# Windowed attention in a five-stage kernel: scores, masks and exponentials of a pair of heads one head ahead, division woven into the next turn

## The chip, the cores and the metric

One NeuronCore of a Trainium2 chip. TensorE (PE), VectorE (DVE), ScalarE (ACT), GpSimd (POOL) and SyncE (SP) each run their own list of instructions in order and meet at semaphores. The metric is the device time of one execution in microseconds; lower is better.

## The reference

The program is an audio tower of two layers on 32 sequences of 512 rows of width 128: a token layer whose output has 256 rows a sequence, windowed attention, a mixture of 32 experts, and then a delta rule and 64 experts. Only the windowed attention is touched. For each sequence it computes, on the normalised activations `h` (and the result is added to the activations):

```
q = (h @ W_q).reshape(Bx, Tx, H, C)            # 8 heads of 64
k = (h @ W_k).reshape(Bx, Tx, H, C)
v = (h @ W_v).reshape(Bx, Tx, H, C)
q = _rms_norm(q, q_norm_w)
k = _rms_norm(k, k_norm_w)
q, k = rope(q), rope(k)
sw_mask = (j <= i) & (j > i - WIN)             # WIN = 128
logits = einsum('bthc,bshc->bhts', q, k) / sqrt(C)
attn = softmax(where(sw_mask, logits, -inf))
out = einsum('bhts,bshc->bthc', attn, v) @ W_o
```

All in float32.

## The kernel before

`windowed_attention` is one stage between two barriers of all engines. It goes over the 32 sequences in a software pipeline. `all_turns` calls, on every engine, `turn(b, a, n, o)` with four sequences at different stages of their way: `b` is in its attention, `a` (one later) has its queries, keys and values projected, rotated and turned, `n` (two later) is normalised, and `o` (one earlier) has its outputs divided, turned and projected. A sequence has 256 rows, that is two tiles of 128.

What each engine does in a turn, and in which order, is written out: a loop over ten steps `s`, with tables of step numbers (`PRODUCTS_AT`, `COPIES_AT`, `ROTARY_AT`, `TURN_QK_AT`, `COPY_QK_AT`) that say after which head a piece of the other sequences' work stands. Nothing but this order and the semaphores sets the time of anything: each engine takes its next instruction when the semaphores that it waits for are there.

The steps, by their functions:

- `score` (TensorE, lines 1276 and 1278) makes the scores of two heads, into two banks of PSUM that all pairs share. It waits until the four masks of the pair before have read the banks.
- `mask_scores` (VectorE, lines 1478 and 1482), for each head: adds the window's mask, takes the maximum (two instructions, of 128 and 256 columns, each followed by one that reads the maximum) and makes the exponential's bias. It writes `masked`, which has two buffers for each parity of the sequence, and so waits for the exponentials of two heads before. Head 0 waits also for `root`, the query norms' inverse.
- `raise_scores` (ScalarE, line 1382) takes the exponentials, `turn_probs` (TensorE, 1287) transposes them into bank 1, `copy_probsT` (ScalarE, 1391) copies them out, and `sum_values` (TensorE, 1297) multiplies by the values, into banks 2 and 3 (head 7: bank 1), with the sum of the exponentials as a 65th column.
- `divide` (VectorE, 1490 and 1494): three reciprocals of these sums and three products, when all eight heads are done. `turn_outputs` (TensorE, 1307), `copy_oT` (ScalarE, 1396), `project_out` (TensorE, 1316) and `add_out` (VectorE, 1500) follow.
- `project` (TensorE, 1242) makes six products of 512 columns; the first two go into banks 2 and 3 of the sequence two before, and wait for its division. `square_or_copy` (ScalarE, 1360 and 1366), `rotate` (VectorE, 1452 to 1458: three products and a sum of squares), `add_rotated` (GpSimd, 1182), `inverse_norms` (GpSimd, 1190 and 1194: a sum and a power) and `scale_keys` (VectorE, 1467: the keys times `root`, two instructions with both inputs in SBUF) follow, then `turn_qk` (TensorE, 1261) and `copy_qkT` (ScalarE, 1373).
- `statistics`, `normalize`, `turn_hn`, `copy_hnT` do the layer norm of `n` (lines 1427 to 1436, 1221, 1353), with `inverse_deviation` on GpSimd (1172, 1175).

In a step, TensorE transposes the exponentials of head s-1 and then sums the values of head s-2:

```
if b is not None and 1 <= s <= H1:
    turn_probs(b, s - 1)
if b is not None and s >= 2:
    sum_values(b, s - 2)
```

Of the kernel before, what the change touches and what calls it, by code (L numbers as in the profile page):

```python
# [998 lines left out]
def windowed_attention(nc, dram, keep):  # L999

    sems = []
    with ExitStack() as ctx:
# [38 lines left out]
        masked = two("masked", [P, 2, 3 * P])  # L1041
# [39 lines left out]
        PRODUCTS_AT = (0, 0, 2, 3, 4, 5)  # L1081
        COPIES_AT = (0, 1, 3, 4, 5, 5)
# [3 lines left out]
        ROTARY_AT = (1, 2, 4, 6)  # L1086

        TURNED = ((0, 1, 2), (1, 0, 3), (0, 0, 1), (1, 1, 3))
        TURN_QK_AT = (7, 8, 8, 9)
        COPY_QK_AT = (7, 8, 9, 9)  # L1090
        STATISTICS, ADD_OUT, NORM, SCALE_KEYS, TURN_HN = 0, 2, 3, 5, 6
        STEPS = H1 + 2
# [21 lines left out]
        with nc.Block() as block:  # L1114
# [98 lines left out]
            def _(pe):  # L1213
# [11 lines left out]
                def project(i, n):  # L1225
# [4 lines left out]
                    if n < 2 and i >= 2:  # L1230

                        pe.wait_ge(o_ready, DIVISIONS * (i - 1))
# [87 lines left out]
                def turn(b, a, n, o):  # L1320
                    for s in range(STEPS):
                        if b is not None and s % 2 == 0 and s < H1:
                            score(b, s // 2)
                        if o is not None and s == 0:
                            turn_outputs(o, 0)
                        if b is not None and 1 <= s <= H1:
                            turn_probs(b, s - 1)
                        if b is not None and s >= 2:
                            sum_values(b, s - 2)
                        if a is not None:  # L1330
                            for i, at in enumerate(PRODUCTS_AT):
                                if at == s:
                                    project(a, i)
                        if o is not None and s == 0:
                            turn_outputs(o, 1)
                        if o is not None and s == 1:
                            project_out(o)
                        if n is not None and s == TURN_HN:
                            turn_hn(n)
                        if a is not None:  # L1340
                            for i, at in enumerate(TURN_QK_AT):
                                if at == s:
                                    turn_qk(a, i)
# [6 lines left out]
            def _(act):  # L1350
# [48 lines left out]
                def turn(b, a, n, o):  # L1399
                    for s in range(STEPS):  # L1400
                        if o is not None and s < PT:
                            copy_oT(o, s)
# [20 lines left out]
            def _(dve):  # L1423
# [80 lines left out]
                def turn(b, a, n, o):  # L1504
# [15 lines left out]
                    if b is not None:  # L1520
                        divide(b)
# [2033 lines left out]
```

## Time and profile before

| | |
|---|---|
| median of 3 runs | 4324.72 us (4324.46 to 4328.07) |
| the profiled execution | 4330.14 us, of which the span is 4328.4 us |
| busy share: PE, DVE, ACT, POOL | 74%, 60%, 37%, 49% |
| granted clock of TensorE, mean over the span | 0.84 |
| the stage of windowed attention | 1238 to 2140 us of the span |
| in it: busy PE, DVE, ACT, POOL | 767, 574, 561, 388 us |
| mean granted clock in it | 0.96 |

A time in the trace is counted from the span's start. Busy time is the union of what an engine has under way; a matmul's end is modelled, and neighbours overlap by some 0.1 us, so that the distance from start to start says more of what an instruction costs than its duration. What stands in brackets behind a row is the idle time before it and what ended it. A matmul in float32 goes through TensorE in several passes, and the passes are counted (x4 for two matmuls, for instance). The granted clock is 1 at 2.4 GHz and 0.5 at 1.2 GHz.

### The profile page before, as it was taken

What the parts mean: (1) busy time and instruction counts of PE and PEld (TensorE: products, weight loads), DVE (VectorE), ACT (ScalarE), POOL (GpSimd) and SP (SyncE); (2) the same over time, 40 slices, a digit from 0 to 9 for tenths busy, and PEclk for the clock granted to TensorE, in tenths of its full rate; (3) what the DMA queues carried; (4) which work ended last, traced back from release to release, by engine and by line L of the source; (5) the groups of instructions that cost most, each with busy time, mean ns of one, the idle gap of its engine ahead of it and who ended that gap; (6) DMA issues with size and microseconds to landing.
All of it is one profiled execution on the core that took longest, in us unless ns stands there. A gap on an engine that the chain in (4) does not pass through costs nothing. (4 is left out here: it accounts for less than half of the span.)

```text
span 4328.4 us, 70491 instructions
## 1 busy us (share of the span) xinstructions
PE 3216.9 (74%) x23803; PEld 2551.7 (59%) x23804; DVE 2596.7 (60%) x7588; ACT 1594.8 (37%) x3152; POOL 2137.2 (49%) x2266
## 2 busy tenths in 40 slices
PE   5499999999968888888641367548777775999960
PEld 4377777777736666666531245436666664988860
DVE  5566767666646666666447951156767776355542
ACT  3144444444336666666410122112222221454430
POOL 0355666656344444444320027611476767766666
PEclk6599999999979999999755567769888886999985
DMA  5100100000063000000012024410011104666662
GB/s 156 35 20 18 23 18 19 21 18 23 4 262 139 1 1 1 1 1 1 6 42 79 0 46 90 93 53 1 15 35 33 35 31 122 216 209 205 203 188 58
DMA packets 230375, 273.12 MB, mean 63 GB/s; under 512 B 44138, under 2 KB 155626, under 8 KB 229994
## 3 DMA queue, kind: packets, MB, share of 16 engines
q1 hardware_dynamic: 184618, 206.62, 15.0%
q0 software_dynamic: 45440, 62.34, 6.5%
q8 instruction: 191, 3.13, 0.3%
q14 instruction: 126, 1.03, 0.1%
HBM read 129.17 MB, written 139.49 MB: 62 GB/s over the span
## 5 line engine op out<-in xcount | busy, mean ns | idle before, releaser
L2650 POOL DMA_INDIRECT pair_rows<-f_n,f_slots x384 | 378.9, 987 | 160.2 <-issue 108.8
L2662 POOL DMA_INDIRECT f_gath<-done_rows,f_slots x384 | 362.5, 944 | 173.6 <-issue 115.5
L418 POOL DMA_INDIRECT t_q_top<-q_rows,t_top_col x256 | 290.0, 1133 | 98.3 <-issue 71.1
L1182 POOL TENSOR_TENSOR w_qk<-w_t 128x512 f32<-128x512 f32 x128 | 162.7, 1271 | 325.3 <-DVE w_t L1456 325.3
L1382 ACT ACTIVATE w_probs<-w_masked,w_bias,w_root 128x128 f32<-128x128 f32 (+1 forms) x512 | 252.5, 542 | 103.8 <-DVE w_bias L1482 103.8
L572 PEld LDWEIGHTS t_sums<-t_v,t_probsT 128*102 128x102 f32 x2048 | 221.8, 178 | 42.6 <-issue 36.1
L733 ACT COPY t_probsT<-t_turned 128x408 f32<-128x408 f32 x256 | 126.9, 496 | 311.2 <-PE t_turned L559 311.2
L2740 PE MATMUL f_bank<-d_mid,d_inv 128*128 128x128 f32 x768 | 179.0, 331 | 71.9 <-ACT d_mid L2979 71.9
L572 PE MATMUL t_sums<-t_v,t_probsT 128*102 128x17 f32 x2048 | 222.2, 242 | 4.6 <-ACT t_probsT L733 4.0
L1478 DVE CUSTOM_DVE_ANT_0 w_masked<-w_bank,w_win_mask 128x128 f32<-128x128 f32 (+1 forms) x512 | 160.7, 352 | 105.5 <-PE w_bank L1278 105.5
L3402 DVE COPY f_hidT<-f_bank 64x512 f32<-64x512 f32 x160 | 109.3, 683 | 177.5 <-PE f_bank L2911 176.2
L1297 PE MATMUL w_bank<-w_v,w_probsT 128*128 128x65 f32 x1536 | 207.5, 273 | 0.0
L3148 DVE TENSOR_TENSOR d_inv<-d_inv,f_bank 128x512 f32<-128x512 f32 x160 | 105.8, 681 | 162.8 <-PE f_bank L2743 162.7
L2733 PE MATMUL f_bank<-d_inv,d_g_low 128*128 128x128 f32 x768 | 131.7, 320 | 93.4 <-DVE d_inv L3148 64.4
L1297 PEld LDWEIGHTS w_bank<-w_v,w_probsT 128*128 128x128 f32 x1536 | 200.9, 199 | 0.1
L726 ACT ACTIVATE t_probs<-t_score,t_low 102x512 f32<-102x512 f32 x256 | 164.3, 689 | 83.7 <-DVE t_low L858 83.6
L2740 PEld LDWEIGHTS f_bank<-d_mid,d_inv 128*128 128x128 f32 x768 | 137.6, 230 | 92.4 <-ACT d_mid L2979 92.4
L1194 POOL TENSOR_TENSOR w_root<-w_root,w_half_neg 128x16 f32<-128x16 f32 x64 | 186.2, 2910 | 5.0
L1287 PE MATMUL w_bank<-keep_ident,w_probs 128*128 128x128 f32 x768 | 141.8, 295 | 62.1 <-ACT w_probs L1382 62.0
L2919 PE MATMUL f_bank<-f_w,f_hidT 64*128 x1280 | 183.6, 285 | 0.9 <-DVE f_hidT L3402 0.9
L2733 PEld LDWEIGHTS f_bank<-d_inv,d_g_low 128*128 128x128 f32 x768 | 112.4, 220 | 117.9 <-DVE d_inv L3148 85.2
L1287 PEld LDWEIGHTS w_bank<-keep_ident,w_probs 128*128 128x128 f32 x768 | 82.5, 143 | 161.5 <-ACT w_probs L1382 149.6
(437 smaller groups left out, 9061.8 us busy)
## 6 DMA issues: line engine op xcount, KB each, us to landing
pair_rows<-w_zeros SPq DMA_DIRECT2D x80, 512.0 KB, 6.6
f_xg<-pair_rows SPq DMA_DIRECT2D x160, 256.0 KB
done_rows<-f_yg SPq DMA_DIRECT2D x160, 256.0 KB
q_xT<-in_xT SPq DMA_DIRECT2D x32, 256.0 KB, 2.8
q_rows<-q_q SPq DMA_DIRECT2D x32, 256.0 KB, 2.8
t_xT<-in_xT SPq DMA_DIRECT2D x32, 256.0 KB, 2.7
t_x<-in_x SPq DMA_DIRECT2D x32, 256.0 KB, 2.9
sum<-r_zeros SPq DMA_DIRECT2D x16, 512.0 KB, 6.0
```

The source lines that it names most:

```text
L418: pool.indirect_dma_start(out=q_top[u][0:TOP, h * HD0:(h + 1) * HD0], out_offset=None, in_=dram["q_rows"], in_offset=bass.IndirectOffsetOn ...
L572: ins = nc.tensor.matmul(sums_bank[u][0:TOP, h * (HD0 + 1):(h + 1) * (HD0 + 1)], probsT[:, m % 2, t, :], v1[u][:, t, h, :], start=(t == 0) ...
L726: nc.scalar.activation(probs[0:TOP, m, :], score_bank[m % HALF_HEADS][0:TOP, :], ACT.Exp, bias=low[i % 2][0:TOP, h:h + 1], scale=-1.0).the ...
L1194: nc.gpsimd.tensor_tensor(root[u][:, :, w, :], root[u][:, :, w, :], half_neg[:, 0:PT * H1].rearrange("p (t h) -> p t h", t=PT), ALU.pow)\
L1287: ins = nc.tensor.transpose(bank[u][1][:, j * P:(j + 1) * P], probs[u][:, h % 2, j * P:(j + 1) * P], keep.ident[:, :])
L1297: ins = nc.tensor.matmul(dst, probsT[u][:, h % 2, j * P:(j + 1) * P], v_sb[u][:, kt, h, :], start=(kt == 0), stop=(j != 1))
L1382: nc.scalar.activation(probs[u][:, h % 2, cols], masked[u][:, h % 2, cols], ACT.Exp, bias=bias[u][:, h, t:t + 1], scale=root[u][:, t, 0, h ...
L2650: pool.indirect_dma_start(out=keep.pair_rows[c], out_offset=bass.IndirectOffsetOnAxis(ap=slots[:, t * TOP_K + k:t * TOP_K + k + 1], axis=0 ...
L2662: pool.indirect_dma_start(out=gath[t % GATHERED][:, k, :], out_offset=None, in_=keep.done_rows[c], in_offset=bass.IndirectOffsetOnAxis(ap= ...
L2733: ins = nc.tensor.matmul(ps_mid(u)[:, t * P:(t + 1) * P], g_low[u][q][:, t, l - 1, :], inv[u][q][:, t, 0, :], start=True, stop=True)
L2740: ins = nc.tensor.matmul(ps_inv[u][:, lo:lo + P], inv[u][q][:, t, 1, :], mid[:, u, t, :], start=True, stop=True)
L2919: ins = nc.tensor.matmul(ps_y[:, j * D:(j + 1) * D], hidT[n % 2][:, j * P:(j + 1) * P], w2[:, :, :].rearrange("p e d -> p (e d)")[:, bass. ...
```

## The change

The loops over steps and their tables go, on TensorE, ScalarE and VectorE, and each turn is written out. The work and its instructions stay the same; GpSimd's order stays too. What changes:

- `masked` becomes one tensor with four buffers, used by head modulo four, for both parities. The mask of a head waits for the exponentials of four heads before.
- VectorE does the masks of heads 2 and 3, 4 and 5, 6 and 7 in pairs, with rotations 1, 2 and 3 behind them. Rotation 3 now stands behind the last mask, and `scale_keys` directly behind rotation 2.
- ScalarE takes the exponentials of head h+1 behind the copy of head h.
- TensorE sums the values of head h behind the transposes of the same head h, with at most one or two pieces of other work between. The last `sum_values` stands behind the last `turn_qk`, and `project_out` behind S1 (the scores of heads 2 and 3) and the transposes of head 1.
- `divide` is split: `invert_sums` and three `divide(o, part)`. They stand at the head of the next turn: the reciprocals, part 0, the first mask, parts 1 and 2, the second mask. The first two `project` wait for parts 0 and 1 each.

The diff, cut to its core:

```
-        masked = two("masked", [P, 2, 3 * P])
+        masked = sb("masked", [P, 4, 3 * P])
...
-                        pe.wait_ge(o_ready, DIVISIONS * (i - 1))
+                        pe.wait_ge(o_ready, DIVISIONS * (i - 2) + n + 1)
...
-                        nc.scalar.activation(probs[u][:, h % 2, cols], masked[u][:, h % 2, cols], ACT.Exp,
+                        nc.scalar.activation(probs[u][:, h % 2, cols], masked[:, h % 4, cols], ACT.Exp,
...
-                    if h >= 2:
-                        dve.wait_ge(probs_ready, 2 * (H1 * i + h - 1))
+                    if H1 * i + h >= 4:
+                        dve.wait_ge(probs_ready, 2 * (H1 * i + h - 3))
...
-                def divide(i):
-                    u = i % 2
+                def invert_sums(i):
                     dve.wait_ge(o_done, H1 * (i + 1))
-                    for values, inverse, _, _ in o_parts(u):
+                    for values, inverse, _, _ in o_parts(i % 2):
                         nc.vector.reciprocal(inverse, values[:, :, HD1]).then_inc(scale_ready, 1)
...
+                def divide(i, part):
+                    values, inverse, dst, heads = o_parts(i % 2)[part]
+                    dve.wait_ge(scale_ready, DIVISIONS * i + part + 1)
```

The new turns, with the `if` lines left out; b, a, n and o as above:

```
TensorE: score(b, 0); project(a, 0); project(a, 1); turn_outputs(o, 0); turn_probs(b, 0);
  turn_outputs(o, 1); sum_values(b, 0); score(b, 1); turn_probs(b, 1); project_out(o);
  project(a, 2); sum_values(b, 1); turn_probs(b, 2); project(a, 3); sum_values(b, 2);
  score(b, 2); turn_probs(b, 3); project(a, 4); sum_values(b, 3); turn_probs(b, 4);
  project(a, 5); sum_values(b, 4); score(b, 3); turn_probs(b, 5); turn_hn(n);
  sum_values(b, 5); turn_probs(b, 6); turn_qk(a, 0); sum_values(b, 6); turn_probs(b, 7);
  turn_qk(a, 1); turn_qk(a, 2); turn_qk(a, 3); sum_values(b, 7)
ScalarE: raise_scores(b, 0); square_or_copy(a, 0); square_or_copy(a, 1); copy_oT(o, 0);
  copy_probsT(b, 0); raise_scores(b, 1); copy_oT(o, 1); copy_probsT(b, 1); raise_scores(b, 2);
  square_or_copy(a, 2); copy_probsT(b, 2); raise_scores(b, 3); square_or_copy(a, 3);
  copy_probsT(b, 3); raise_scores(b, 4); square_or_copy(a, 4); copy_probsT(b, 4);
  raise_scores(b, 5); square_or_copy(a, 5); copy_probsT(b, 5); raise_scores(b, 6);
  copy_hnT(n); copy_probsT(b, 6); raise_scores(b, 7); copy_qkT(a, 0); copy_probsT(b, 7);
  copy_qkT(a, 1); copy_qkT(a, 2); copy_qkT(a, 3)
VectorE: invert_sums(o); divide(o, 0); mask_scores(b, 0); divide(o, 1); divide(o, 2);
  mask_scores(b, 1); statistics(n); rotate(a, 0); mask_scores(b, 2); mask_scores(b, 3);
  rotate(a, 1); add_out(o); normalize(n); mask_scores(b, 4); mask_scores(b, 5);
  rotate(a, 2); scale_keys(a); mask_scores(b, 6); mask_scores(b, 7); rotate(a, 3)
```

How the instructions stand, at three places. First TensorE, at the end of a turn. `w_hn` is the transpose of the normalised rows, `w_probs` that of the exponentials, `w_v,w_probsT` the sum over values, `w_qk` the transposes of queries and keys (four to a piece), `w_qkT` the next turn's scores. Before:

```order
L1287 MATMUL w_bank<-keep_ident,w_probs 128x128 x3
L1297 MATMUL w_bank<-w_v,w_probsT 128x65 x3
L1221 MATMUL w_bank<-keep_ident,w_hn 128x128 x2
L1287 MATMUL w_bank<-keep_ident,w_probs 128x128 x3
L1297 MATMUL w_bank<-w_v,w_probsT 128x65 x3
L1261 MATMUL w_bank<-keep_ident,w_qk 128x128 x4
L1287 MATMUL w_bank<-keep_ident,w_probs 128x128 x3
L1297 MATMUL w_bank<-w_v,w_probsT 128x65 x3
L1261 MATMUL w_bank<-keep_ident,w_qk 128x128 x8
L1297 MATMUL w_bank<-w_v,w_probsT 128x65 x3
L1261 MATMUL w_bank<-keep_ident,w_qk 128x128 x4
L1276 MATMUL w_bank<-w_qkT 128x128 x2
```

The same place after the change (a line here is 8 lower, and on VectorE 54 to 56 higher, since the file has changed):

```order
L1279 MATMUL w_bank<-keep_ident,w_probs 128x128 x3
L1213 MATMUL w_bank<-keep_ident,w_hn 128x128 x2
L1289 MATMUL w_bank<-w_v,w_probsT 128x65 x3
L1279 MATMUL w_bank<-keep_ident,w_probs 128x128 x3
L1253 MATMUL w_bank<-keep_ident,w_qk 128x128 x4
L1289 MATMUL w_bank<-w_v,w_probsT 128x65 x3
L1279 MATMUL w_bank<-keep_ident,w_probs 128x128 x3
L1253 MATMUL w_bank<-keep_ident,w_qk 128x128 x12
L1289 MATMUL w_bank<-w_v,w_probsT 128x65 x3
L1268 MATMUL w_bank<-w_qkT 128x128 x2
```

Before, the sum over values behind a transpose is that of the head before; now it is that of the same head, and the last sum stands between the last transpose of keys and the next scores.

Second VectorE, from the last mask of a turn to the next turn's first. Before:

```order
L1482 SCALAR_TENSOR_TENSOR w_bias<-w_top,w_root 128x2
L1490 RECIPROCAL w_scale<-w_bank 128x7 x2
L1490 RECIPROCAL w_scale<-w_bank 128x2
L1494 TENSOR_TENSOR w_o<-w_bank,w_scale 128x448 x2
L1494 TENSOR_TENSOR w_o<-w_bank,w_scale 128x2x64
L1478 ISA w_masked,w_top<-w_bank,w_win_mask 128x128
```

After:

```order
L1513 TENSOR_REDUCE w_sum_sq<-w_squares 128x8
L1544 RECIPROCAL w_scale<-w_bank 128x7 x2
L1544 RECIPROCAL w_scale<-w_bank 128x2
L1550 TENSOR_TENSOR w_o<-w_bank,w_scale 128x448
L1533 ISA w_masked,w_top<-w_bank,w_win_mask 128x128
L1533 ISA w_top 128x1
L1533 ISA w_masked,w_top<-w_bank,w_win_mask 128x256
L1533 ISA w_top 128x1
L1537 SCALAR_TENSOR_TENSOR w_bias<-w_top,w_root 128x2
L1550 TENSOR_TENSOR w_o<-w_bank,w_scale 128x448
L1550 TENSOR_TENSOR w_o<-w_bank,w_scale 128x2x64
```

The last rotation has come ahead of the reciprocals, and a whole mask stands between the first and second division.

Third VectorE, around the scaling of the keys (`w_qk<-w_qk,w_root`). Before:

```order
L1458 TENSOR_REDUCE w_sum_sq<-w_squares 128x8
L1478 ISA w_masked,w_top<-w_bank,w_win_mask 128x128
L1478 ISA w_top 128x1
L1478 ISA w_masked,w_top<-w_bank,w_win_mask 128x256
L1478 ISA w_top 128x1
L1482 SCALAR_TENSOR_TENSOR w_bias<-w_top,w_root 128x2
L1467 TENSOR_TENSOR w_qk<-w_qk,w_root 128x512 x2
L1478 ISA w_masked,w_top<-w_bank,w_win_mask 128x128
```

After:

```order
L1507 TENSOR_TENSOR w_t<-w_bank,w_cos_w 128x512
L1509 TENSOR_TENSOR w_t<-w_bank,w_sin_w 128x8x32
L1511 TENSOR_TENSOR w_t<-w_bank,w_sin_w 128x8x32
L1513 TENSOR_REDUCE w_sum_sq<-w_squares 128x8
L1522 TENSOR_TENSOR w_qk<-w_qk,w_root 128x512 x2
L1533 ISA w_masked,w_top<-w_bank,w_win_mask 128x128
```

The mask that stood between the third rotation (number 2) and the scaling has moved ahead of the rotation.

## Rows read from the trace of the kernel before

**Rows 1.** Busy time by stretch (windows): stretch, length, PE, PEld, DVE, ACT, POOL, clock, DMA.

```profile
1238.00:2140.00 902.00, 767.16 (x5056) 549.23 (x5056) 574.48 (x2267) 560.51 (x1184) 387.90 (x318) 0.96 0.11 46
```

**Rows 2.** Timeline of TensorE over one turn: start, length, line, what, count, [idle before].

```profile
1602.55 0.49 PE L1276 MATMUL w_bank<-w_qkT 64*128 64x128 f32 x4 [0.93 <-DVE w_top L1478]
...
1603.78 0.55 PE L1287 MATMUL w_bank<-keep_ident,w_probs 128*128 128x128 f32 x3 [0.31 <-ACT w_probs L1382]
...
1605.99 0.55 PE L1287 MATMUL w_bank<-keep_ident,w_probs 128*128 128x128 f32 x3 [0.76 <-ACT w_probs L1382]
...
1608.38 0.55 PE L1287 MATMUL w_bank<-keep_ident,w_probs 128*128 128x128 f32 x3 [0.78 <-ACT w_probs L1382]
...
1610.26 0.78 PE L1297 MATMUL w_bank<-w_v,w_probsT 128*128 128x65 f32 x6
1610.88 0.61 PE L1261 MATMUL w_bank<-keep_ident,w_qk 128*128 128x128 f32 x4
1612.16 0.49 PE L1276 MATMUL w_bank<-w_qkT 64*128 64x128 f32 x4 [0.67 <-ACT w_qkT L1373]
...
1613.02 0.66 PE L1307 MATMUL w_bank<-keep_ident,w_o 128*128 128x128 f32 x4
1613.51 1.88 PE L1242 MATMUL w_bank<-w_W_k,w_hnT 128*128 128x512 f32 x4
...
1615.66 0.49 PE L1287 MATMUL w_bank<-keep_ident,w_probs 128*128 128x128 f32 x3
1616.50 2.05 PE L1316 MATMUL w_bank<-w_W_o,w_oT 128*128 128x128 f32 x16 [0.35 <-ACT w_oT L1396]
...
1619.34 0.55 PE L1287 MATMUL w_bank<-keep_ident,w_probs 128*128 128x128 f32 x3
1619.72 0.78 PE L1297 MATMUL w_bank<-w_v,w_probsT 128*128 128x65 f32 x6
1620.34 1.08 PE L1242 MATMUL w_bank<-w_W_v,w_hnT 128*128 128x512 f32 x2
...
1629.30 0.49 PE L1276 MATMUL w_bank<-w_qkT 64*128 64x128 f32 x4 [0.94 <-DVE w_top L1478]
```

**Rows 3.** Timeline of VectorE: a rotation's start, division, masks, a bias.

```profile
1604.58 0.69 DVE L1452 TENSOR_TENSOR w_t<-w_bank,w_cos_w 128x512 f32<-128x512 f32 x1
...
1611.08 0.31 DVE L1490 RECIPROCAL w_scale<-w_bank 128x7 f32<-128x7 f32 x3 [3.77 <-PE w_bank L1297]
1611.32 1.35 DVE L1494 TENSOR_TENSOR w_o<-w_bank,w_scale 128x448 f32<-128x448 f32 x3
1613.12 0.29 DVE L1478 CUSTOM_DVE_ANT_0 w_masked<-w_bank,w_win_mask 128x128 f32<-128x128 f32 x1 [0.44 <-PE w_bank L1278]
...
1624.32 0.29 DVE L1478 CUSTOM_DVE_ANT_0 w_masked<-w_bank,w_win_mask 128x128 f32<-128x128 f32 x1 [0.59 <-PE w_bank L1278]
...
1625.00 0.16 DVE L1482 SCALAR_TENSOR_TENSOR w_bias<-w_top,w_root 128x2 f32<-128x2 f32 x1
```

**Rows 4.** Timeline of ScalarE: a copy and the exponentials of a head.

```profile
1619.92 0.48 ACT L1391 COPY w_probsT<-w_bank 128x384 f32<-128x384 f32 x1 [1.73 <-PE w_bank L1287]
1620.32 0.98 ACT L1382 ACTIVATE w_probs<-w_masked,w_bias,w_root 128x128 f32<-128x128 f32 x2
```

**Rows 5.** Timeline of GpSimd: the add behind that rotation, and a power.

```profile
1606.02 1.27 POOL L1182 TENSOR_TENSOR w_qk<-w_t 128x512 f32<-128x512 f32 x1 [3.32 <-DVE w_t L1456]
...
1623.15 2.91 POOL L1194 TENSOR_TENSOR w_root<-w_root,w_half_neg 128x16 f32<-128x16 f32 x1
```

**Rows 6.** The scaling of keys by its line: count, shortest/median/longest ns, first start.

```profile
L1467 DVE TENSOR_TENSOR w_qk<-w_qk,w_root x64: 677/679/1744, 1250.0 to 2095.1; 128x512 f32<-128x512 f32 x64
```

**Rows 7.** Timeline of GpSimd in the stage's first turn.

```profile
1249.95 1.26 POOL L1182 TENSOR_TENSOR w_qk<-w_t 128x512 f32<-128x512 f32 x1
```

**Rows 8.** Timeline of TensorE in the next turn.

```profile
1635.72 1.38 PE L1297 MATMUL w_bank<-w_v,w_probsT 128*128 128x65 f32 x6
...
1640.56 0.49 PE L1276 MATMUL w_bank<-w_qkT 64*128 64x128 f32 x4 [0.67 <-ACT w_qkT L1373]
```

More of the change, by code:

```diff
@@ L1320, in turn @@
                 def turn(b, a, n, o):
[L1321 to L1343, printed above, removed]
@@ new lines, in turn @@
+                    if b is not None:
+                        score(b, 0)
+                    if a is not None:
+                        project(a, 0)
+                        project(a, 1)
+                    if o is not None:
+                        turn_outputs(o, 0)
+                    if b is not None:
+                        turn_probs(b, 0)
+                    if o is not None:
+                        turn_outputs(o, 1)
+                    if b is not None:
+                        sum_values(b, 0)
+                        score(b, 1)
+                        turn_probs(b, 1)
@@ new lines, in turn @@
+                    if o is not None:
+                        project_out(o)
+                    if a is not None:
+                        project(a, 2)
+                    if b is not None:
+                        sum_values(b, 1)
+                        turn_probs(b, 2)
+                    if a is not None:
+                        project(a, 3)
+                    if b is not None:
+                        sum_values(b, 2)
+                        score(b, 2)
+                        turn_probs(b, 3)
@@ new lines, in turn @@
+                    if a is not None:
+                        project(a, 4)
+                    if b is not None:
+                        sum_values(b, 3)
+                        turn_probs(b, 4)
+                    if a is not None:
+                        project(a, 5)
+                    if b is not None:
+                        sum_values(b, 4)
+                        score(b, 3)
+                        turn_probs(b, 5)
+                    if n is not None:
+                        turn_hn(n)
@@ new lines, in turn @@
+                    if b is not None:
+                        sum_values(b, 5)
+                        turn_probs(b, 6)
+                    if a is not None:
+                        turn_qk(a, 0)
+                    if b is not None:
+                        sum_values(b, 6)
+                        turn_probs(b, 7)
+                    if a is not None:
+                        turn_qk(a, 1)
+                        turn_qk(a, 2)
+                        turn_qk(a, 3)
+                    if b is not None:
+                        sum_values(b, 7)
@@ L1399, in turn @@
                 def turn(b, a, n, o):
[L1400 to L1416 removed]
+                    if b is not None:
+                        raise_scores(b, 0)
@@ new lines, in turn @@
+                    if a is not None:
+                        square_or_copy(a, 0)
+                        square_or_copy(a, 1)
+                    if o is not None:
+                        copy_oT(o, 0)
+                    if b is not None:
+                        copy_probsT(b, 0)
+                        raise_scores(b, 1)
+                    if o is not None:
+                        copy_oT(o, 1)
+                    if b is not None:
+                        copy_probsT(b, 1)
+                        raise_scores(b, 2)
```

115 lines of the change are left out of this document (71 added, 44 removed).

## Prediction

> **What bounds the kernel now.** I read the busy times by stretch first. The change touches only `windowed_attention`, which fills 902 of the 4328.4 us, and in it TensorE is busy 767 us, VectorE 574, ScalarE 561, GpSimd 388 [rows 1]. A barrier stands at either end of the stage, so a microsecond that its loop loses is one off the kernel. Then I read TensorE's timeline over one turn of the loop, to see where it waits.
>
> A turn without a disturbance runs from pair S3 at 1602.55 to the next S3 at 1629.30, 26.75 us [rows 2]. I call the score pairs S0 to S3, the masks M0 to M7, the exponentials E0 to E7, the transposes of the probabilities T0 to T7, ScalarE's copies of these C0 to C7, and the sums over values V0 to V7. From start to next start, when nothing waits, S takes 0.86 us, T 0.38, V 0.62, a transpose of outputs 0.49, the two first projections 0.86 each (1.88 recorded for both), a later one 1.0 (1.08 recorded, less the overlap), the output projection 1.98 [rows 2]. A transpose of queries or keys takes 0.44: 1608.38 to 1610.26 is 1.88, less one T and one V, for two of them; the transpose of `hn` is half of one. The turn's work is 4x0.86 + 2x0.49 + 2x0.86 + 4x1.0 + 8x0.38 + 8x0.62 + 1.98 + 0.22 + 4x0.44 = 22.1 us. The other 4.6 us are waits: S3 for mask M5 1.0 (idle 0.94 in its row), T5 for E5 0.38, T6 for E6 0.97, T7 for E7 0.95, S0 for the last copy of keys 0.84, the output projection for a copy 0.46 [rows 2]. So TensorE is the bound, with 17% of holes, and 22.1 us is the floor of a turn.
>
> On top come stretches at the lower level of TensorE's clock (1.2 instead of 2.4 GHz). The V at 1635.72 is recorded at 1.38 us instead of 0.78, and the turn from S0 at 1612.16 to S0 at 1640.56 takes 28.40 us instead of 26.75 [rows 2, 8]. Ten such stretches stand in the loop, one in each third turn, each just behind the holes before T6 and T7 (idle 0.76 and 0.78) [rows 2]. They cost 10 x 1.65 = 16.5 us.
>
> **The change, part by part.** No instruction is added or removed: 256 masks, as many exponentials, the same matmuls. The chains that it re-lays I walk with the starts above. Other prices: M starts 0.96 after its S, and its bias is ready 0.83 after M's start, at a pitch of 0.75 [rows 2, 3]. E follows the bias by 0.03, is done 0.99 later and frees ScalarE after 0.88; C takes 0.48 [rows 4]. From T's start to its V's earliest start I get 0.55 + 0.03 + 0.48 + 0.04 = 1.10. T's 0.55 is in the row of 1605.99 [rows 2].
>
> *Tail of the turn before.* V7 now stands behind the last transpose of keys and covers 0.62 of the 0.84 that S0 waits for it: 0.22 stays, 0.62 gained.
>
> *Head.* The reciprocals start 0.82 after V7's start, the first division 0.24 later, taking 0.62 (its share of the 1.35 for all three, with the overlap) [rows 2, 3]. With S0 at time 0, V7 is at -0.84, the division ends at 0.84, and the first projection, which waits for that part alone, starts at 0.88: nothing lost. M0 stands between the first and second division and can't start before 0.96. So the second division starts at 1.71 and ends at 2.33, and the second projection waits from 1.74 to 2.36: **0.62 lost**. The transpose of outputs 0 follows at 3.22, T0 at 3.71. The transpose of outputs 1 waits for the copy of outputs 0, behind a squaring on ScalarE, until 4.58: **0.48 lost**. The output projection comes later, behind S1 and T1, and waits no more (0.46 gained).
>
> *Middle.* E1 to E5 are ready before T1 to T5, because masks and exponentials run a head ahead. Between T and V of heads 1 to 4 stands a projection or more (1.0 against the 0.72 that a copy leaves uncovered). No loss up to T5 at 18.20. S3 comes at 17.34 without its wait for M5, since M5 is done at 14.9 (1.0 gained), and T5 without its 0.38.
>
> *End.* Here V stands directly behind its own T, where before a T and V of different heads alternated. V5 has only the transpose of `hn` as cover: 1.10 - 0.38 - 0.22, **0.48 lost**. V6 has one transpose of keys: **0.28 lost**. Both get the copy's latency that the old order hid. T6 waits for E6, and that for M6.
>
> M6's start is the disputed term. VectorE scales the keys directly behind rotation 2. GpSimd starts adding that rotation 1.44 us after the rotation began and takes 1.27 [rows 3, 5]. So the scaling (16.80) falls inside the add (16.38 to 17.65). Before, the mask M5 stood between, and the median of the 64 scalings is 0.68 us. The slowest, at 1250.02, fell into an add that ran from 1249.95 on and took 1.74, that is until 0.55 after the add's end [rows 6, 7]. I price every turn like that one: scaling ends at 18.8 instead of 18.0, M6 starts at 18.73 instead of 18.30, E6 ends at 20.58, T6 starts at 20.62: **0.70 lost**. T7 waits 0.27 for E7, and the last transpose of keys 0.38 for a copy of keys that stands behind C7. T7 comes at 22.6, V7 at 24.69, the next S0 at 25.53.
>
> The page SBUF — State Buffer of the Trainium skill (section Who interferes with whom) says that a VectorE operation with two SBUF inputs and a GpSimd operation that reads SBUF take a shared port, and that the later one "fully blocks". By that rule every turn pays, which gives the 25.5 us; if the one row were chance, the turn would be 25.1. But this trace doesn't agree everywhere: the bias at 1625.00 has two SBUF inputs, falls inside GpSimd's power from 1623.15 to 1626.06, and took its usual 0.16 us [rows 3, 5].
>
> *Rotation 3* moves behind M7, to 20.2. GpSimd's add is done at 22.9, in time for the transpose at 23.4; the power behind it (2.91) at 26.2, that is 0.64 into the next turn, and M0, which waits for it, starts at 0.96. Slack 0.3, cost nothing. *Four buffers for two*: no wait on them shows in the stage; they let M2 and M3 start without E0 and E1. Their own price is nothing, from 0 to 0.1 us.
>
> **Sum.** Losses 0.62 + 0.48 + 0.48 + 0.28 + 0.70 + 0.27 + 0.38 + 0.22 = 3.4, and 22.1 + 3.4 = 25.5 us, 1.2 below 26.75. Over 31 turns that is 38 us. The slow stretches of the clock: the longest run of holes in the new tail is idle 0.3, 0.5 and 0.1 us, no two of 0.76 and 0.78, so I take them as gone: 16.5 us more, between 0 (all stay) and 16.5. Ends of the stage: the last turn has no projections as cover before and after, nothing. Together 54 us. The profiled execution took 4330.14 us, 0.13% over the median of 4324.72; the gain is taken off the median: **4270 us**.
>
> **Rivals.** *The clock stays*: one slow stretch in three turns as now. The turn gains 1.2 us only: 4325 - 38 = **4287 us**. For it speaks that TensorE still has over 3 us of holes, now also at the head. The page TensorE: Matmul & The Clock Gate (section What's actually happening) ties the lower level to idle time; here the clock fell while TensorE worked more than half the time before it, so the page doesn't decide it.
>
> *The scaling isn't held up*: 25.1 us, 13 us better, **4257 us**. The median of 0.68 speaks for it, but a scaling of the old loop comes after the add and not beside it.
>
> *The holes only move*: the bank's release at the head and the copies at the end take back the 1.2 us, and the turn stays 26.75 with the clock as it is: **4325 us**. That needs 1.2 us of latency that I overlooked; the walk has 15 hand-overs between engines, 0.03 to 0.1 us each, so it would take nearly all of them mispriced.
>
> *Slower*: T and V of the same head stand together, and TensorE executes in order. If ScalarE, with its E of the next head ahead of each squaring and copy, is late with C each time, all eight V show the whole 0.72 instead of 0.76 in all: 8 x 0.72 - 0.76 = 5.0 us more, 30.5 a turn, against 27.3 (26.75 and a third of 1.65): 3.2 x 31 = 99 us slower, **4424 us**. It decides from 1.8 us, that is when two or three more heads are uncovered. Against it: ScalarE is busy 62% only [rows 1], and four of the eight have 1.0 us or more of projections as cover.
>
> **How the numbers follow.** Forecast 0.52; clock stays 0.20; scaling free 0.14; holes move 0.06; slower 0.08. That makes faster by over 0.2% (8.7 us, about what a measurement of this kernel can tell from no change) 0.86, within it 0.06, slower 0.08. The range goes from 4245 (25.1 us a turn, and 0.4 us of my latencies too dear) to 4303 (26.0 us a turn and every slow stretch kept: 31 x 0.7 = 22 us), and leaves the two last cases out.
>
> **What would show it.** In the new trace: from S0 to S0 25.5 us; the second projection idle after the first, waiting for the division; S3 without a wait for M5; the scaling of keys at a mean near 1.1 us (1.5 and 0.68) instead of 0.68; T6 and T7 still behind E6 and E7, but by less; no V at 1.38 us inside the loop. Wrong would be: a turn over 26.5 us with TensorE waiting for C in most heads (the slower case), or M0 waiting for the root, which would mean that rotation 3 is too late.

## The result, and the profile after

| | before | after |
|---|---|---|
| median, four executions each | 4326.40 us | 4281.88 us (4269.29 to 4288.89) |
| profiled execution, span | 4328.4 us | 4267.6 us |
| ratio, 95% interval | | 0.9891 (0.9863 to 0.9918) |
| stage of windowed attention, first transpose of `hn` to start of the last `add_out` | 901.3 us | 847.4 us |
| in front of it, behind it | 1238.3, 2188.7 us | 1231.8, 2188.4 us |
| from S0 to S0, undisturbed turn | 26.77 us | 25.59 us |
| slow stretches of the clock, behind the stage's start and up to the last S0 | 10, and the start of a longer one | 0 |

The change makes the kernel 1.1% faster. The forecast was 4270 us with 4245 to 4303 around it. The stage itself lost 53.9 us in the profiled execution, and 54 us was the sum; a part of that agreement is luck, as the point on the total below shows.

I keep the names of the prediction (S, M, E, T, C, V). A slow stretch is one at a granted clock of 0.5. The stage of every kernel begins in one, which ends here 5.9 us behind the first S0; I count those behind it, up to the last S0, and call this part the loop.

First TensorE's timeline over one turn of the changed kernel. The columns are those of [rows 2]. In this file L1268 is the first line of a score pair, L1279 a T, L1289 a V, L1234 a projection, L1299 a transpose of outputs, L1308 the output projection, L1253 a transpose of queries or keys.

```profile
1603.46 0.88 PE L1289 MATMUL w_bank<-w_v,w_probsT 128*128 128x65 f32 x6 [0.35 <-ACT w_probsT L1415]
1604.85 0.55 PE L1279 MATMUL w_bank<-keep_ident,w_probs 128*128 128x128 f32 x3 [0.51 <-ACT w_probs L1406]
...
1606.85 0.55 PE L1279 MATMUL w_bank<-keep_ident,w_probs 128*128 128x128 f32 x3
...
1608.59 0.63 PE L1253 MATMUL w_bank<-keep_ident,w_qk 128*128 128x128 f32 x4 [0.33 <-ACT w_qkT L1397]
1609.06 0.78 PE L1289 MATMUL w_bank<-w_v,w_probsT 128*128 128x65 f32 x6
1609.89 0.49 PE L1268 MATMUL w_bank<-w_qkT 64*128 64x128 f32 x4
...
1610.88 1.10 PE L1234 MATMUL w_bank<-w_W_k,w_hnT 128*128 128x512 f32 x2
1612.28 1.12 PE L1234 MATMUL w_bank<-w_W_k,w_hnT 128*128 128x512 f32 x2 [0.30 <-DVE w_o L1550]
...
1614.66 0.63 PE L1299 MATMUL w_bank<-keep_ident,w_o 128*128 128x128 f32 x4 [0.49 <-ACT w_oT L1420]
...
1617.08 1.95 PE L1308 MATMUL w_bank<-w_W_o,w_oT 128*128 128x128 f32 x16
...
1627.06 0.49 PE L1268 MATMUL w_bank<-w_qkT 64*128 64x128 f32 x4
...
1635.48 0.49 PE L1268 MATMUL w_bank<-w_qkT 64*128 64x128 f32 x4
```

S3 (1627.06) no longer waits for mask 5, which cost 0.94 us of idle time [rows 2], S0 (1609.89) no longer shows idle time, and the output projection neither. New holes stand before the second projection (0.30), the transpose of outputs 1 (0.49), V5 (0.35) and the last transpose of keys (0.33). The one before T6 is smaller (0.51 for 0.76).

VectorE in the same turn. L1550 is a division, L1533 a mask, L1522 the scaling of the keys:

```profile
1610.12 0.62 DVE L1550 TENSOR_TENSOR w_o<-w_bank,w_scale 128x448 f32<-128x448 f32 x1
1610.85 0.29 DVE L1533 CUSTOM_DVE_ANT_0 w_masked<-w_bank,w_win_mask 128x128 f32<-128x128 f32 x1
...
1611.61 0.82 DVE L1550 TENSOR_TENSOR w_o<-w_bank,w_scale 128x448 f32<-128x448 f32 x2
...
1626.62 1.99 DVE L1522 TENSOR_TENSOR w_qk<-w_qk,w_root 128x512 f32<-128x512 f32 x2
1628.53 0.28 DVE L1533 CUSTOM_DVE_ANT_0 w_masked<-w_bank,w_win_mask 128x128 f32<-128x128 f32 x1
```

GpSimd beside it, the add of rotation 2 and the power behind that of rotation 3:

```profile
1607.45 2.91 POOL L1186 TENSOR_TENSOR w_root<-w_root,w_half_neg 128x16 f32<-128x16 f32 x1
...
1626.19 1.27 POOL L1174 TENSOR_TENSOR w_qk<-w_t 128x512 f32<-128x512 f32 x1 [1.98 <-DVE w_t L1511]
```

The two scalings take 1.99 us together, since the first starts inside the add (it alone is recorded at 1.39 us and ends 0.55 us after the add, the second at 0.68). By its line, over the whole stage (shortest, median and longest in ns; [rows 6] has it before):

```profile
L1522 DVE TENSOR_TENSOR w_qk<-w_qk,w_root x64: 677/1032/1743, 1243.5 to 2037.3; 128x512 f32<-128x512 f32 x64
```

And the busy times of 740 us of the loop (columns as in [rows 1]; there, over the whole stage, the granted clock was 0.96):

```profile
1300.00:2040.00 740.00, 675.20 (x4569) 488.45 (x4569) 542.53 (x2050) 503.08 (x1069) 350.46 (x288) 1.00 0.04 17
```

TensorE is busy 91% of these 740 us at a granted clock of 1.00.

### The profile page after: what moved, and what is told of

Its sections match the earlier page's. It is cut to its first block and busy times, and to the rows that moved or that the text cites. A ratio compares the mean times of both kernels' runs of the same rounds, so it can differ in the third digit from the quotient of the medians.

```text
span 4267.6 us, 70521 instructions
## 1 busy us (share of the span) xinstructions
PE 3202.6 (75%) x23804; PEld 2545.3 (60%) x23804; DVE 2624.5 (61%) x7588; ACT 1592.7 (37%) x3152; POOL 2138.0 (50%) x2266
## 3 DMA queue, kind: packets, MB, share of 16 engines
q14 instruction: 126, 1.03, 0.1%
## 5 line engine op out<-in xcount | busy, mean ns | idle before, releaser
L1289 PEld LDWEIGHTS w_bank<-w_v,w_probsT 128*128 128x128 f32 x1536 | 197.6, 193 | 100.3 <-ACT w_probsT L1415 85.5
L1533 DVE CUSTOM_DVE_ANT_0 w_masked<-w_bank,w_win_mask 128x128 f32<-128x128 f32 (+1 forms) x512 | 162.3, 354 | 111.0 <-PE w_bank L1270 107.1
L1289 PE MATMUL w_bank<-w_v,w_probsT 128*128 128x65 f32 x1536 | 208.4, 272 | 19.1 <-ACT w_probsT L1415 15.0
L3482 DVE SCALAR_TENSOR_TENSOR f_bank<-f_gath,f_share,f_bank 128x128 f32<-128x128 f32 x320 | 113.1, 354 | 98.4 <-ACT f_bank L3135 89.3
L1415 ACT COPY w_probsT<-w_bank 128x384 f32<-128x384 f32 x256 | 123.0, 480 | 135.4 <-PE w_bank L1279 135.4
```

Source lines behind the costliest of these rows:

```text
L1289: ins = nc.tensor.matmul(dst, probsT[u][:, h % 2, j * P:(j + 1) * P], v_sb[u][:, kt, h, :], start=(kt == 0), stop=(j != 1))
L3482: nc.vector.scalar_tensor_tensor(out=acc[t % 2][:, 0:D], in0=gath[t % GATHERED][:, k, :], scalar=share[:, t, k:k + 1], in1=acc[t % 2][:, 0 ...
```

## The experiments

I read each run by the length of its turns (S0 to S0), which repeat to 0.02 us, and by its stage. A total contains the other stages too: over the 14 profiled executions of this study the time in front of the stage ran from 1231.8 to 1251.7 us and the time behind it from 2186.9 to 2195.8. Each ratio is to the kernel before in the same series; stages and turns are those of the one profiled execution of each kernel.

**The changed kernel again, twice.** The same file.

> The changed kernel itself, unchanged. Its profiled execution took 4269 us, three others 4278 to 4289; before spread over 10 us. Theory A: the spread comes from the loop of windowed attention, where slow stretches of TensorE's clock turn up in some executions and not in others. Then an execution of over 4278 us shows such stretches between 1270 and 2050 us and a mean turn over 25.59 us. Theory B: it comes from other stages. Then the turns are 25.59 us and the stage takes 847 to 849 us whatever the total.

> The changed kernel once more. Theory (its loop never sees a slow stretch, and its spread comes from outside the stage): turns of 25.59 us, the stage 848 us, whatever the total. Rival: at another place in time the loop has slow stretches, and the turns are longer on average, 25.9 us or more.

Medians 4285.15 us (ratio 0.9890, 0.9874 to 0.9907) and 4282.49 (0.9888, 0.9866 to 0.9910). Both have turns of 25.59 us from the second on, no slow stretch in the loop, and stages of 848.1 and 847.7 us, at totals of 4276.5 and 4282.7 us in the profile. The loop isn't the source of the spread: 5.7 and 7.4 us of the difference to the first profiled execution lie in front of the stage, 2.5 and 7.4 behind it. Theory A of the first text is refuted for these two executions.

**The kernel before, again.** The same file.

> The kernel before, unchanged. Theory (the ten slow stretches of the clock fall into step with the turns: after each the turn is 1.65 us longer, and three turns come to the same place again): again one in each third turn, a mean turn 27.3 to 27.4 us, the stage 901 us, and a spread of the totals that comes from other stages. Rival (in step only in the one execution profiled first): fewer or more of them, the stage anywhere from 885 to 915 us.

Median 4329.49 us (ratio 0.9999, 0.9990 to 1.0009). The turns are 26.77, 28.40, 26.76 and so on, with ten slow stretches again, 81.9 us apart; the stage takes 901.3 us. So the pattern is fixed, and the comparison of the two stages (901.3 in both against 847.4 to 848.1) isn't luck of one execution.

**The masks' two buffers back.**

```
-        masked = sb("masked", [P, 4, 3 * P])
+        masked = two("masked", [P, 2, 3 * P])
...
-                    if H1 * i + h >= 4:
-                        dve.wait_ge(probs_ready, 2 * (H1 * i + h - 3))
+                    if h >= 2:
+                        dve.wait_ge(probs_ready, 2 * (H1 * i + h - 1))
```

> The changed kernel with two buffers of masked scores for each parity again, and the old wait of a mask for the exponentials two heads before. Theory (the gain is in the order, the buffers are never waited for): a turn 25.59 us, no row of VectorE waiting for exponentials, same total. Rival (the four buffers let the masks run ahead): masks 3 and 5 wait for E1 and E3, turn 26 us or more, 13 us or more slower.

Median 4284.09 us (0.9881, 0.9864 to 0.9898) beside 4285.15 for the changed kernel in the same series. The turns are 25.59 us, but for one with a slow stretch, 27.02 (the hole before its T6 is 0.86 us instead of 0.51). So this order isn't free of them in every execution. What VectorE waited for in the loop, in this kernel:

```profile
DVE w_scale L1544 <- PE w_bank L1289: 100.3, 29, 4.5
DVE w_masked L1533 <- PE w_bank L1270: 85.0, 58, 1.8
```

Nowhere in the stage does a mask wait for an exponential. The four buffers give nothing that the measurement can tell; the gain is in the order.

**Mask 5 back between rotation 2 and the scaling.**

```
                         mask_scores(b, 4)
-                        mask_scores(b, 5)
                     if a is not None:
                         rotate(a, 2)
+                    if b is not None:
+                        mask_scores(b, 5)
+                    if a is not None:
                         scale_keys(a)
```

> The changed kernel with mask 5 back between rotation 2 and the scaling of the keys. Theory (the scaling is held up by GpSimd's add that it falls into, 0.43 us a turn of it on the path): the scaling is back at 0.68 us each, mask 6 starts right after its scores, the wait of T6 for E6 falls from 0.7 to 0.3 us, and a turn takes 25.15 us instead of 25.59, 14 us in all. Rival (mask 6 isn't what T6 waits for in the end, or mask 5 being later holds up E5 and T5): 25.6 or more.

Median 4270.09 us (0.9848, 0.9831 to 0.9865), 15 us less than the changed kernel. The scaling by its line, and the waits of TensorE in a turn that are left:

```profile
L1522 DVE TENSOR_TENSOR w_qk<-w_qk,w_root x64: 677/679/1744, 1254.8 to 2033.0; 128x512 f32<-128x512 f32 x64
```

```profile
1608.28 0.88 PE L1289 MATMUL w_bank<-w_v,w_probsT 128*128 128x65 f32 x6 [0.32 <-ACT w_probsT L1415]
...
1612.92 0.63 PE L1253 MATMUL w_bank<-keep_ident,w_qk 128*128 128x128 f32 x4 [0.33 <-ACT w_qkT L1397]
...
1616.61 1.13 PE L1234 MATMUL w_bank<-w_W_k,w_hnT 128*128 128x512 f32 x2 [0.29 <-DVE w_o L1550]
...
1618.99 0.63 PE L1299 MATMUL w_bank<-keep_ident,w_o 128*128 128x128 f32 x4 [0.49 <-ACT w_oT L1420]
```

The idle time before T6 is gone, the median of the scaling is 0.68 us again, and a turn takes 25.09 us, 0.50 less. The neighbour on the other engine, not the scaling's own work, had cost this. In SBUF — State Buffer (section Who interferes with whom) the Trainium skill says that a VectorE instruction with two SBUF inputs contends with a GpSimd instruction that reads SBUF. This run agrees with it for the add: 1.39 us inside it, 0.68 behind it. What no run here shows is the port itself.

**All divisions ahead of mask 0.**

```
                         divide(o, 0)
+                        divide(o, 1)
+                        divide(o, 2)
                     if b is not None:
                         mask_scores(b, 0)
-                    if o is not None:
-                        divide(o, 1)
-                        divide(o, 2)
```

> The changed kernel with all three divisions ahead of the first mask. Theory (the second projection waits 0.6 us only for the mask that stands between the divisions, but what bounds the head is the chain division, mask 0, E0, squarings, copy of outputs 0): the second projection's wait goes, mask 0 starts 0.56 us later, the transpose of outputs 1 waits longer for its copy, and the turn is 25.9 us, 9 us slower in all. Rival (the projection's wait is the price of the weaving): a turn 0.5 us shorter, 25.1.

Median 4296.14 us (0.9911, 0.9893 to 0.9928), 11 us more than the changed kernel. TensorE in a turn:

```profile
1606.19 0.49 PE L1268 MATMUL w_bank<-w_qkT 64*128 64x128 f32 x4
...
1611.11 0.63 PE L1299 MATMUL w_bank<-keep_ident,w_o 128*128 128x128 f32 x4 [0.98 <-ACT w_oT L1420]
```

The second projection waits no more, and the transpose of outputs 1, at S0 + 4.92 instead of + 4.77, idles 0.98 us instead of 0.49. An undisturbed turn is 25.74 us, 0.15 longer (I expected 0.3). The rest of the 11 us is the clock: six slow stretches turned up in the loop, one in each fifth turn, at 1.0 us each.

**The last sum over values behind the last transpose, in the kernel before.**

```
-                        if b is not None and s >= 2:
+                        if b is not None and 2 <= s < STEPS - 1:
                             sum_values(b, s - 2)
...
                                     turn_qk(a, i)
+                        if b is not None and s == STEPS - 1:
+                            sum_values(b, s - 2)
```

> The kernel before with one part of the change alone: the last sum over values (V7) behind the last transpose of keys. Theory (the piece pays only together with the woven division): S0 comes 0.2 us sooner, but V7 is 0.8 us later, the division ends at S0 + 1.6, and the transpose of outputs 0 and the projections behind it wait 0.7 us for it; a turn 27.3 us instead of 26.77, some 15 us slower. Rival (V7 simply fills the hole before S0): a turn 0.6 us shorter, 26.2, 20 us faster.

Median 4345.29 us (1.0025, 1.0004 to 1.0047). A turn takes 27.42 us instead of 26.77:

```profile
1607.79 0.55 PE L1287 MATMUL w_bank<-keep_ident,w_probs 128*128 128x128 f32 x3 [0.76 <-ACT w_probs L1384]
...
1610.18 0.55 PE L1287 MATMUL w_bank<-keep_ident,w_probs 128*128 128x128 f32 x3 [0.78 <-ACT w_probs L1384]
...
1612.55 0.63 PE L1261 MATMUL w_bank<-keep_ident,w_qk 128*128 128x128 f32 x4 [0.33 <-ACT w_qkT L1375]
...
1615.48 0.66 PE L1307 MATMUL w_bank<-keep_ident,w_o 128*128 128x128 f32 x4 [0.70 <-DVE w_o L1496]
```

As expected, the transpose of outputs 0 waits 0.70 us for the division. By the turns alone the kernel would be 20 us slower; its stage took 903.0 us, only 1.7 longer, because one was left of the ten slow stretches. The piece of the change that fills the hole before S0 doesn't pay by itself; in the changed kernel, with the division in the next turn's head, it does.

This run says more of the clock. The holes before T6 and T7 are the same here, 0.76 and 0.78 us, in every turn but those with a slow stretch, and the clock falls only once in the turns before the last, where it fell ten times in the kernel before. So two such holes together aren't enough; what the longer turn (27.42 us), or the hole that went from before S0, has to do with it, no run separates.

**Rotation 2 behind mask 5, in the kernel before.**

```
-        ROTARY_AT = (1, 2, 4, 6)
+        ROTARY_AT = (1, 2, 5, 6)
```

> The kernel before with rotation 2 behind mask 5 instead of ahead of it, one number. Theory (the masks' lead alone only moves the hole): S3's wait of 1.0 us and T5's 0.4 go, the scaling of keys falls into GpSimd's add and takes 1.5 us, mask 6 starts when it did, and T6 and T7 wait as long as all of it; a turn 26.7 us, total within 5 us of before. Rival (the waits are separate and add up): a turn 25.4 us, 40 us faster.

Median 4410.48 us (1.0183, 1.0136 to 1.0230), 78 us slower. My theory was right on every row and wrong on the total. TensorE at the end of a turn, then VectorE there:

```profile
1614.33 0.39 PE L1221 MATMUL w_bank<-keep_ident,w_hn 128*128 128x128 f32 x2
1616.60 0.55 PE L1287 MATMUL w_bank<-keep_ident,w_probs 128*128 128x128 f32 x3 [1.88 <-ACT w_probs L1382]
...
1619.23 0.90 PE L1287 MATMUL w_bank<-keep_ident,w_probs 128*128 128x128 f32 x3 [1.03 <-ACT w_probs L1382]
1619.93 1.38 PE L1297 MATMUL w_bank<-w_v,w_probsT 128*128 128x65 f32 x6
```

```profile
1612.79 1.99 DVE L1467 TENSOR_TENSOR w_qk<-w_qk,w_root 128x512 f32<-128x512 f32 x2
1614.70 0.28 DVE L1478 CUSTOM_DVE_ANT_0 w_masked<-w_bank,w_win_mask 128x128 f32<-128x128 f32 x1
```

S3 and T5 wait no more, the scaling takes 1.99 us, and T6 comes 5.13 us after the last projection's start (1611.47) where it came 5.45 after it before. The holes before S3, T5, T6 and T7 are hardly larger in sum (2.91 us idle for 2.79 [rows 2]). But they now stand together, 1.88 and 1.03 us within 5 us, and behind them the clock falls: the V at 1619.93 is recorded at 1.38 us. Such stretches reach into every turn, many of them longer than before, the granted clock over the 740 us is 0.87, and the turns take 27.2 to 31.0 us. The stage takes 966.2 us, 64.9 more than before; in the profiled execution 13.4 more lie in front of it, where the code is the same:

```profile
1300.00:2040.00 740.00, 652.66 (x3964) 477.39 (x3961) 466.97 (x1783) 442.85 (x926) 303.81 (x250) 0.87 0.07 28
```

**The hole filled, in both.** Transposes of `hn` made several times over, in front of T6; the result is the same.

```
-                    for t in range(PT):
+                    for t in 3 * tuple(range(PT)):
                         ins = nc.tensor.transpose(bank[1 - u][2][:, t * P:(t + 1) * P], hn[u][:, t, :],
                                                   keep.ident[:, :])
```

> The kernel before, with the two transposes of hn made three times over (four more transposes of 128 columns, the same result, 0.44 us in front of T6's hole of 0.97). They add no time while T6 waits for E6 anyway. Theory (the slow stretches come from the holes before T6 and T7 standing together, not from the total of waits): without them no V at 1.38 us in the loop, turns of 26.77 us all through, 16 us faster than before. Rival (0.44 us is too little, or the stretches don't hang on these holes): ten slow stretches as now, no change within 5 us; if the filler lies on the path, 14 us slower.

With four more transposes in each turn the kernel before becomes **faster**: median 4319.04 us (0.9968, 0.9955 to 0.9981), 12 us less; its stage takes 879.8 us for 901.3, 21.6 less.

```profile
1600.62 0.84 PE L1221 MATMUL w_bank<-keep_ident,w_hn 128*128 128x128 f32 x6
1601.78 0.55 PE L1287 MATMUL w_bank<-keep_ident,w_probs 128*128 128x128 f32 x3 [0.32 <-ACT w_probs L1382]
...
1604.16 0.55 PE L1287 MATMUL w_bank<-keep_ident,w_probs 128*128 128x128 f32 x3 [0.77 <-ACT w_probs L1382]
```

All undisturbed turns stay at 26.76 us: the filler lies in the hole, whose idle rest is 0.32 for 0.76. The ten slow stretches are gone, and the last distance from S0 to S0, which held a longer one, fell from 29.79 to 27.08 us. So these stretches hang on the hole before T6 (the one before T7 is still 0.77), and they cost what was priced: 10 x 1.65 and 2.7, of the 21.6 us by which the stage is shorter. The remaining 2.4 us lie in its ends. Less idle time before T6 is enough to be rid of them. That idle time alone doesn't bring them, as the kernel with the last sum moved shows.

The same in the kernel with rotation 2 late (`5 * tuple(range(PT))`):

> The kernel before with rotation 2 behind mask 5 (4410 us, turns of 27 to 31 us with a slow stretch in nearly each), and the two transposes of hn made five times over (eight more, 0.9 us in a hole of 1.9). Theory (the moved hole costs nothing by itself, the clock makes the 80 us of it): turns of 26.8 us or a third of them with a slow stretch, 4325 to 4345 us, 65 to 85 us faster than without the filler though it does more work. Rival (the later mask 6 itself costs the time): 4405 us or more.

Median 4360.07 us (1.0069, 1.0043 to 1.0094), 50 us faster than without the filler. Its undisturbed turn takes 26.68 us, below the 26.77 of the kernel before. The rival, that the late mask 6 costs the time in itself, is refuted: the stage is 44.8 us shorter with more work in it (921.4 for 966.2). But holes of 1.0 us before both T6 and T7 are left, and three turns in four still have a slow stretch; the filler got 50 us back and not the 65 to 85 expected.

**A better head, and both corrections.** Divisions 0 and 1 ahead of mask 0, division 2 behind it, and ScalarE's squarings behind the copies:

```
                         divide(o, 0)
+                        divide(o, 1)
                     if b is not None:
                         mask_scores(b, 0)
                     if o is not None:
-                        divide(o, 1)
                         divide(o, 2)
...
                         raise_scores(b, 0)
-                    if a is not None:
-                        square_or_copy(a, 0)
-                        square_or_copy(a, 1)
                     if o is not None:
                         copy_oT(o, 0)
                     if b is not None:
                         copy_probsT(b, 0)
+                    if a is not None:
+                        square_or_copy(a, 0)
+                    if b is not None:
                         raise_scores(b, 1)
                     if o is not None:
                         copy_oT(o, 1)
+                    if a is not None:
+                        square_or_copy(a, 1)
```

> The changed kernel with divisions 0 and 1 both ahead of mask 0 (division 2 behind it), and on ScalarE the copy of outputs 0 and of T0 right behind E0, the two squarings later. Theory (the head is bound by division 1 and by the copy of outputs 0 standing behind both squarings): the second projection's wait of 0.6 us and the 0.5 us before the transpose of outputs 1 go, 0.3 to 0.4 come back before V0 and T0; a turn 24.9 us instead of 25.59, 21 us faster than the changed kernel. Rival (the late squarings hold up rotation 0 and the third product): 25.4 or more.

> The reordered head and the scaling of keys behind mask 5 together. Theory (the two holes are separate): a turn 24.4 us, 36 us faster than the changed kernel, 85 us faster than before. Rival (with less slack, M0's wait for the root or a slow stretch of the clock takes some back): 24.7 or more.

The head alone: median 4273.40 us (0.9860, 0.9816 to 0.9905), turns of 24.97 us but for three with a slow stretch (the first turn among them), 0.62 less than the changed kernel. The expected 24.9 holds. In front of the one at 1666.8 us the rows show 0.35 and 0.51 us of idle time before V5 and T6, the same as in the turns without one. With the scaling behind mask 5 as well: median 4247.59 us (0.9811, 0.9765 to 0.9856), turns of 24.48 us from the second on, the stage 814.6 us, no slow stretch in the loop. That is the fastest kernel of the study, 85 us below the kernel before in its series. Its head:

```profile
1603.86 0.49 PE L1268 MATMUL w_bank<-w_qkT 64*128 64x128 f32 x4
...
1604.85 1.96 PE L1234 MATMUL w_bank<-w_W_k,w_hnT 128*128 128x512 f32 x4
...
1608.00 0.63 PE L1299 MATMUL w_bank<-keep_ident,w_o 128*128 128x128 f32 x4 [0.40 <-ACT w_oT L1420]
...
1628.33 0.49 PE L1268 MATMUL w_bank<-w_qkT 64*128 64x128 f32 x4
```

The projections run through (1.96 us for both), and the transpose of outputs 1 comes at S0 + 4.14 instead of + 4.77.

## Why the prediction was right, point by point

- **The turn.** Forecast 25.5 us, measured 25.59 in three executions. The floor of 22.1 and the losses of 3.4 us hold as a sum; singly they are off by 0.1 or 0.2 in both directions. Read from start to start in the turn from 1609.89, the eight losses come to 3.7 us and the rest to 21.9, so that two errors cancel. A V before a score pair costs 0.71 from start to start and not 0.62; a projection before a V 0.86 and not 1.0.
- **Tail of the turn before.** S0 follows V7's start by 0.83 us, as 0.84 was taken; its idle time went.
- **Head.** The second projection was to start at S0 + 2.36 and starts at + 2.39. The transpose of outputs 1 was to start at + 4.58 and starts at + 4.77: its loss is 0.60 from start to start, where 0.48 was taken. The experiment with the divisions at once shows what the walk says of the two: the first hole covers part of the second, and to take it away alone gains nothing.
- **Middle.** S3 without its wait: right, it stands at S0 + 17.17 (forecast 17.34).
- **End.** V5 at + 19.15 (forecast 19.30), T6 at + 20.54 (20.62). T7, at + 22.54, has no idle time in its row, because the recorded end of V6 reaches up to it; from start to start the 0.27 us are there.
- **The scaling in the add.** Priced from one row of 64, and right: 1.99 us for both, 0.50 us of the turn by the experiment (0.43 in the sum). The trace of after repeats the exception too: a bias of two columns inside a power isn't held up (0.16 us in all 32 cases). Why the add holds up the scaling and the power doesn't hold up the bias stays open. Order and semaphores, then, aren't all that sets a time in this kernel: a neighbour on another engine and the clock do too.
- **Rotation 3.** The power ended at S0 + 0.47 (forecast 0.64), mask 0 started at + 0.96. No wait.
- **Four buffers**: nothing, as priced.
- **The clock.** Ten slow stretches in the loop of before, none in any of the three executions of after. The 16.5 us are right for these ten. That the hole before T6 has a part in them was argued from where they stood; the filled hole shows it. That the new tail is rid of them because no two holes of 0.76 and 0.78 stand in it isn't shown. The kernel with the last sum moved has just these two in 28 of its turns without a fall, and kernels with the new tail have one (two buffers), three (better head) and six (divisions at once) in their loops. Here the prediction was right with a reason too simple.
- **Ends of the stage.** Taken as nothing. From the last S0 to the end it now takes 1.5 us more (34.4 for 32.9), perhaps because V stands behind its own T without projections between, which no run tests. The turn before it (29.80 us) lost a slow stretch of 3.0 us that the prediction didn't count. The first turn takes 26.15 us and not 25.59, so that it gains 0.6 and not 1.2. It comes out as a gain of 1.0.
- **The total.** 54 us were expected off the median, and the stage gave 53.1 to 53.9 in three executions of after against two of before. That this is the 54 of the sum to 0.1 us is luck: the turns gave 36.3 us (31 x 1.17) where 38 were taken, the ten stretches 16.4, and first turn and ends made up the rest. The medians differ by 44.5 us here, and by 49.0 and 48.8 in the other two series. The difference, 4 to 9 us, isn't in the stage. In the profiled executions the time in front of the stage and behind it varies by 20 and 9 us, which is more than what is sought, and both together come to 3427.0 and 3428.2 us in the two executions of before, and 3420.1, 3428.4 and 3435.0 in the three of after. Yet the other orders lean the same way: in each of them the median comes out worse than its stage by up to 13 us (58.9 us gained with the better head, for 68.8 in its stage; 12.2 with the filled hole, for 21.6). So "a microsecond that its loop loses is one off the kernel" isn't borne out to the microsecond. Whether a changed kernel gives something back outside the stage, or the executions fell so, stays open.

The rivals: the clock didn't stay as it was, the scaling wasn't free, and the holes didn't only move. The slower case, V uncovered behind its own T, is real only at heads 5 and 6, where 0.48 and 0.28 us were priced.

## What to carry to other kernels

Where one engine is busy five sixths of a loop and the others wait on it, walk one turn: start-to-start costs from the trace, each hand-over from the nearest row. Here such a walk gave the turn to 0.1 us, and those of five further orders to 0.2 us, before they ran. The total of a sixth, rotation 2 late, was missed by 78 us, since the walk knew nothing of the clock. Price the clock with it: look where the slow stretches stand, and count holes that stand together apart from holes that are spread. Take the outcome as a chance, though, and not as a rule: the same two holes brought ten slow stretches at one length of the turn and one at another. When an operation of VectorE with two inputs in SBUF is moved, see what GpSimd does at the new place.

## What the runs showed of the hardware

- Four needless transposes in each turn, laid into a hole before T6, made the kernel 12 us faster (4319 for 4331 us), since TensorE's clock stayed at its upper level in the loop. In the worst case, rotation 2 late, the stage became 65 us longer, with the lower level in every turn; the same order with filler has undisturbed turns of 26.68 us, no longer than before, so that I put the 65 us down to the clock.
- Two holes of 0.76 and 0.78 us before T6 and T7 bring the clock down ten times in the 30 turns before the last in one order (turns of 26.76 us), and once in 30 in another (27.42 us). The lower level needs no long pause: in the kernel before, TensorE was busy for 3.44 of the 5.3 us from 1630.0 to 1635.3, with holes of 0.76 and 0.78 us, and the clock fell at 1635.3.
- The slow stretches fall into step with the loop. Before, 26.77 + 28.40 + 26.76 us repeat ten times in each of two executions at the same places of the turn; with the divisions at once it is every fifth turn, with rotation 2 late and the hole filled a pattern of four turns.
- A tensor-by-tensor product on VectorE with both inputs in SBUF, 0.68 us alone, takes 1.39 us when it starts 0.43 us into GpSimd's add of 128x512, and 1.74 when it starts 0.07 us into it: both end 0.55 us after the add. In 30 turns of the kernel before it starts 0.06 us before the add's end, and takes its 0.68 us. A bias of 128x2 inside a power of 128x16 takes its 0.16 us all the same.
